# Staging the next tile's rows ahead of a group's projections instead of behind them

### What does this kernel compute?

```python
xn = layernorm(x)                        # over the 1024 channels
q, k, v = xn @ wq.T, xn @ wk.T, xn @ wv.T   # split into 16 heads of 64
qf, kf = elu(q) + 1, elu(k) + 1
kv    = einsum('bhsd,bhse->bhde', kf, v)    # summed over the whole sequence
denom = sum(qf * k_sum, -1) + 1e-6          # k_sum: kf summed over the sequence
attn  = (einsum('bhsd,bhde->bhse', qf, kv) / denom) @ wo.T + bo
xr, xk = mixes of xn with xn of the position before
ffn   = sigmoid(xr @ W_r.T) * (square(relu(xk @ W_k.T)) @ W_v.T)
return x + attn + ffn
```

### What was edited?

In the loop over groups, the call that stages a group of the next tile moves from behind `p1_proj` to ahead of it. `t_group` of the next group stays where it was, ahead of both. No instruction is added, dropped or resized.

```diff
             if gg + 1 < ngroups:
                 tj = (gg + 1) // GPT
                 evabs[gg + 1] = t_group(tj % 2, (gg + 1) % GPT, gg + 1)
+            if ti + 1 < ntiles:
+                do_stage(ti + 1, g_in)
             evAB = evabs.pop(gg)
             evac4 = evAB[1]
             p1_proj(q, evAB, g_in, gg)
-            if ti + 1 < ntiles:
-                do_stage(ti + 1, g_in)
             if prev is not None:
                 p1_kv(prev[0], prev[1], prev[2])
```

### What does the profiler show before the change?

The page is one execution under the profiler, slowest core; times in us unless marked ns, Lnnn a source line. Parts: engine busy times, 40 slices in busy tenths (PEclk is TensorE's granted clock), DMA queues, the critical chain, the costliest instruction groups (busy, mean ns, idle before and its releaser), DMA issues.

```text
span 2374.0 us, 26895 instructions; the slowest of 8 cores (2364.8 to 2374.0 us)
## 1 busy us (share of the span) xinstructions
PE 1864.7 (79%) x8919; PEld 820.5 (35%) x9092; DVE 1461.1 (62%) x2235; ACT 569.5 (24%) x1026; POOL 459.3 (19%) x395
## 2 busy tenths in 40 slices
PE   0008888878888678989889788898897988988977
PEld 0004444444444323333333233333332433323333
DVE  0015666666666658668577586685866856858663
ACT  0023334434434021221221212202122122021220
POOL 0000101010101104123132141230321412304123
PEclk9999999999999879899899898998998989989988
DMA  9992548522222202012021120211211212112111
GB/s 107 115 150 63 114 118 156 115 86 72 90 72 80 63 19 90 31 59 69 29 82 46 45 82 26 71 59 32 90 36 54 71 37 72 54 36 72 36 36 63
DMA packets 112522, 165.88 MB, mean 70 GB/s; under 512 B 66865, under 2 KB 83249, under 8 KB 111938
## 3 DMA queue, kind: packets, MB, share of 16 engines
q0 software_dynamic: 25136, 98.58, 16.4%
q1 hardware_dynamic: 87250, 65.57, 11.4%
HBM read 113.78 MB, written 65.01 MB: 75 GB/s over the span
## 4 chain that ended last, share of the span: by engine, by line
PE 40%; DVE 24%; issue 14%; ACT 11%; SPq 5%; DMA 3%; POOL 1%; DVEq 1%; ACTq 0%; POOLq 0%
PE B L586 11%; PE B L648 8%; PE B L659 8%; PE B L670 7%; SPq L445 5%; DVE aT L359 3%; DVE aT L559 3%; DVE rb L622 3%; ACT eT L562 3%; ACT xn_tm L248 3%; ACT xn_tm L245 3%; PE B L551 2%; DVE diffT L514 2%; DVE xk L523 2%; DMA wbf_wv<-wv 2%
## 5 line engine op out<-in xcount | busy, mean ns | idle before, releaser
L708 POOL TENSOR_TENSOR tt<-tt,x 128x1024 f32<-128x1024 f32 x64 | 165.8, 2590 | 841.5 <-DVE tt L694 834.6
L551 PE MATMUL B<-XF,WT_wq 128*128 128x512 bf16 x1002 | 239.0, 389 | 90.8 <-DVE qm L565 71.5
L339 PE MATMUL B<-WT_wk,XF 128*128 128x512 bf16 x962 | 234.6, 387 | 95.7 <-DVE kf_tm L366 95.2
L648 PE MATMUL B<-WT_wr,xr 128*128 128x512 bf16 x998 | 266.0, 411 | 2.2 <-issue 0.8
L586 PE MATMUL B<-xk,WT_wkf 128*128 128x512 bf16 x1002 | 250.6, 413 | 2.3 <-issue 1.1
L659 PE MATMUL B<-WT_wvf,k_act 128*128 128x512 bf16 x1004 | 251.3, 393 | 1.2 <-issue 0.2
L677 ACT ACTIVATE poolr<-B 128x512 f32<-128x512 f32 x128 | 76.4, 597 | 713.2 <-PE B L648 649.0
L349 PE MATMUL B<-WT_wv,XF 128*128 128x512 bf16 x1023 | 244.3, 382 | 0.1
L670 PE MATMUL B<-WT_wo,qm 128*128 128x512 bf16 x1009 | 240.7, 380 | 0.8
L519 DVE SCALAR_TENSOR_TENSOR xr<-diffT,mur_sb,XF 128x512 bf16<-128x512 f32 x128 | 208.1, 1626 | 13.9 <-DVE diffT L514 0.5
L704 POOL TENSOR_TENSOR x<-x,bo_bc 128x1024 f32<-128x1024 f32 x64 | 150.6, 2352 | 292.8 <-DMA x<-x 273.7
(11 more groups left out here) (70 smaller groups left out, 2152.9 us busy)
## 6 DMA issues: line engine op xcount, KB each, us to landing
x_tm<-x SPq DMA_DIRECT2D x64, 512.0 KB, 3.6
x<-x POOLq DMA_DIRECT2D x64, 512.0 KB, 4.9
y<-tt POOLq DMA_DIRECT2D x64, 512.0 KB, 3.0
xnt<-XF POOLq DMA_DIRECT2D x128, 128.0 KB, 2.7
XF<-xnt SPq DMA_DIRECT2D x112, 132.0 KB, 2.7
wbf_wk<-wk POOLq DMA_DIRECT2D x1, 2048.0 KB, 23.5
wbf_wv<-wv POOLq DMA_DIRECT2D x1, 2048.0 KB, 42.0
wbf_wq<-wq POOLq DMA_DIRECT2D x1, 2048.0 KB, 61.0
```

Source lines behind the costliest of these rows:

```text
L339: ev = E("pe", lambda e, q=q, c=c, g_in=g_in, h=h, kb=kb: e.matmul(PS[kb][:, :], XF[q][:, c, 16 + 128 * g_in:16 + 128 * g_in + 128], WT["w ...
L551: e.matmul(PS[bank][:, :], WT["wq"][:, c, dc * 128:(dc + 1) * 128], XF[q][:, c, 16:528], start=(c == 0), stop=(c == NCH - 1)),
L648: b_r=b_r: e.matmul(PS[b_r][:, :], xr[q][:, c, g_in * 128:(g_in + 1) * 128], WT["wr"][:, c, h * 512:(h + 1) * 512], start=(c == 0), stop=( ...
L708: ev_t4 = E("gps", lambda e, pa=pa: e.tensor_tensor(tt3[pa], tt3[pa], x2, ALU.add), waits=[h_t3[(ga, 0)], h_t3[(ga, 1)]], inc="gps", fwait ...
```

### What were the times without the change?

| what | before |
|---|---|
| device time, median of 2 runs | 2380.28 us (2380.03 to 2380.54) |
| the profiled execution: its time, its span | 2375.5 us, 2374.0 us |
| spans of the 8 cores | 2364.8 to 2374.0 us |
| TensorE matmul busy | 1864.7 us (79%) |
| VectorE busy | 1461.1 us (62%) |
| ScalarE busy | 569.5 us (24%) |
| GpSimd busy | 459.3 us (19%) |
| 250 to 330 us: PE, DVE, ACT busy of 80 us | 65.41, 49.40, 31.71 us |
| 700 to 780 us: PE, DVE, ACT busy of 80 us | 67.69, 49.73, 30.96 us |

### What was expected?

Phase 1 was taken as bound by a VectorE-ScalarE chain, not TensorE; 51 us from about 59 periods plus some 2 us at the sequence change gave 2380 - 53 = 2327 us, 2317 to 2343 in 8 of 10 cases.

### Did it help?

The changed kernel took 2336.3 us (median of 11 runs), the kernel before 2380.28 us (median of 10). The kernel became faster; whether by a little more or a little less than 2% this interval leaves open. The seven times of the change lie between 2324.87 and 2349.2 us. The two profiled executions took 2375.5 and 2325.15 us, 50.4 us apart.

What follows compares the result with a forecast made beforehand.

Steps and rivals of the forecast that it cites:

- The chain that sets the period: Phase 1: a chain alternating between VectorE and ScalarE, not TensorE, sets the group period of 9.76 us; new period 8.90 us.
- TensorE's own pace: Last groups of phase 1, which stage nothing: they follow each other every 7.99 us, the floor under the new period.
- The 0.86 us and the slot: VectorE: the XF copies leave the chain, 0.86 us, and fit its 0.99 us wait before st_mean, ending at about 642.85.
- The count of about 59 periods: Phase 1 loop: of 60 staged groups about 59 periods gain, 51 us in all.
- The 2 us at the change of sequence: Where the sequence changes: sum passes can run beside the extraction, some 2 us more gained.
- The way to a slower kernel, late x rows: SyncE queue: x loads late behind weight transposes, 16 us at each of five tiles, 80 us, time 2407 us.
- main term: Phase 1: about 59 periods shortened from 9.76 to 8.90 us, 51 us gained.

### Why was the prediction right, and which of its terms were not?

**The main cause.** The kernel became faster because the two copies of the transposed rows, on VectorE, no longer stand between the normalizing pass and the next eviction, but where VectorE waits for ScalarE's sum pass anyway. The period of a group fell from 9.76 to 8.90 us. With the staging moved but the copies put back behind it, the period was 9.76 us again and the kernel took 2376.64 us (ratio to the kernel before 0.9984); with the copies moved alone and the staging left behind the projection it was 8.90 us and 2325.37 us (0.9758). The change itself took 2331.17 us (0.9803), the kernel before 2379.56 us.

**The chain that sets the period: right.** The prediction read the loop as a ring of VectorE and ScalarE steps, with TensorE waiting at the end of each round. TensorE's wait for the eviction, 87.0 us between 250 and 850 us before, was 54.7 us after. TensorE's own pace, 7.99 us for a group, was read from two rows that do not match: at 792.03 us two matmuls of the group have already run, at 784.04 us none. The row before it in the same chain does match, and 784.04 - 776.04 = 8.00 us leaves the forecast as it was:

```profile
776.04 1.67 PE B L339 x7
```

It is the order on VectorE that counts, not its load: its busy time is unchanged (1461.1 and 1462.0 us). The Trainium skill ("Perfetto Trace Analysis", section "Identifying the Most-Contended Engine") advises to take the engine of highest occupancy first. No engine's work was cut here, so this case shows a gain of another kind. The section "Optimization Strategy" of the same page, to look for the gaps and for what ends them, fits: the gap of 0.99 us ahead of `st_mean` and the wait behind `kf_tm` named the two ends of the chain.

**The 0.86 us and the slot: right, and narrowly.** The copies were forecast to end 0.13 us before VectorE would have been let go by ScalarE. The distance from the last cast to `st_mean` stayed 1.67 us, so they are hidden whole; after the change they end at 644.80 us and `st_mean` starts at 644.93, so the same 0.13 us is all that is left of the slot.

**The count of about 59 periods: right, and the loop's start, which the sum left out, cost little.** The forecast counted about 59 periods that gain 0.86 us each. From group 1 on 58 did, and one more became a period without staging. At the start, the staging of group 4 now stands ahead of the first eviction, and its x rows come late, since their load is issued behind the transposed loads of the weights in the SyncE queue. The timeline at the start, before:

```profile
177.90 0.69 DVE L359 TENSOR_SCALAR aT<-B 128x512 f32<-128x512 f32 x1 [2.46 <-PE B L339]
```

and after:

```profile
170.02 3.33 SPq L445 DMA_TRANSPOSE WT_wv<-wbf_wv  x2
...
173.50 10.25 SPq L242 DMA_DIRECT2D x_tm<-x  x3
...
178.39 1.06 ACT L245 ACTIVATE xn_tm<-x_tm 128x1024 bf16<-128x1024 f32 x1 [4.50 <-DMA x_tm<-x]
...
183.26 0.68 DVE L359 TENSOR_SCALAR aT<-B 128x512 f32<-128x512 f32 x1
```

The first eviction waited for TensorE before, and for x rows and their staging after: it started 3.73 us behind the loop's first projection before (174.17 to 177.90 us) and 5.83 us after (177.43 to 183.26 us). The next period makes this good: it took 11.18 us before and 8.91 us after. So the first eviction of group 1 started 14.91 us behind the first projection before and 14.74 us after; that it came 3.1 us later on the clock (192.17 instead of 189.08 us) is the later first projection of this execution, ahead of which both programs stage and load alike. As a mean over the eight cores the distance is 14.25 us before and 14.80 us after, so in these executions the start cost about half a microsecond. With the copies moved and the staging left in place it is 13.48 us.

**The 2 us at the change of sequence: wrong.** The forecast was that the sum passes would run beside the extraction of the kv sums, and that this would save some 2 us. They do run beside it, but the copies of the next group now stand between the extraction and `st_mean`, and there no wait is left to hide them. Timeline of VectorE before (first two rows) and after, around that point:

```profile
493.06 0.68 DVE L359 TENSOR_SCALAR aT<-B 128x512 f32<-128x512 f32 x1
...
509.35 0.68 DVE L359 TENSOR_SCALAR aT<-B 128x512 f32<-128x512 f32 x1
```

```profile
471.45 0.68 DVE L359 TENSOR_SCALAR aT<-B 128x512 f32<-128x512 f32 x1
...
482.80 0.23 DVE L414 CAST kvblk<-B 64x64 bf16<-64x64 f32 x1
483.40 0.42 DVE L298 COPY XF<-B 128x512 bf16<-128x512 bf16 x1
483.93 0.42 DVE L301 COPY XF<-B 128x512 bf16<-128x512 bf16 x1
484.27 0.14 DVE L251 TENSOR_SCALAR st_mean<-st_xsum 128x1 f32<-128x1 f32 x1
...
486.65 0.68 DVE L359 TENSOR_SCALAR aT<-B 128x512 f32<-128x512 f32 x1
```

The extraction adds 16.29 - 9.76 = 6.53 us to a period before and 15.20 - 8.90 = 6.30 us after: 0.2 us are saved, not 2. With the staging moved and the copies left behind it the extraction added 15.34 - 9.76 = 5.58 us: running the sum passes beside it saves about 0.95 us, and the copies take most of that back.

**The way to a slower kernel, late x rows: real, and small.** The prediction feared that x rows stuck in the SyncE queue behind the weight transposes of phase 2 might cost 16 us at each of five tiles. One such meeting in the trace after:

```profile
299.56 17.55 SPq L202 DMA_TRANSPOSE WT_wo<-wbf_wo  x8
...
316.86 0.68 DVE L359 TENSOR_SCALAR aT<-B 128x512 f32<-128x512 f32 x1
317.26 18.75 SPq L242 DMA_DIRECT2D x_tm<-x  x4
...
321.72 1.06 ACT L245 ACTIVATE xn_tm<-x_tm 128x1024 bf16<-128x1024 f32 x1 [0.74 <-DMA x_tm<-x]
...
326.61 0.68 DVE L359 TENSOR_SCALAR aT<-B 128x512 f32<-128x512 f32 x1
```

Eight transposes held the queue for 17.55 us, and the load behind them made ScalarE wait 0.74 us; that period took 326.61 - 316.86 = 9.75 us. But x rows are asked for two groups ahead, and this covers nearly all of it. All periods of the staged part that are longer than the regular one, the change of sequence aside, add up to 4.9 us after, against 2.3 us before, on this core, and to some 5 to 8 us against 2 to 3 us on the eight; the longest wait for x rows in them was 1.47 us.

**The sum.** The forecast was a gain of 53 us and a time of 2327 us. Measured by the medians it was 48.4 us and 2331.17 us, by the mean of the eight profiled spans 48.0 us (2369.2 to 2321.2). The sum held because its main term did; what is missing are the 2 us at the change of sequence and the longer periods with late x rows, for which the sum had no term. On the profiled core, from the first eviction of group 1 to that of the last group, 49.0 us were gained: 58 x 0.86 = 49.9, and 9.76 - 8.00 = 1.8 for one period fewer that stages, and 0.2 at the change of sequence, less 4.9 - 2.3 = 2.6 for late rows and the like (49.3; the rest is rounding). The later start of this execution takes 3.1 back, so the last group's eviction came 46.0 us sooner (747.43 instead of 793.38 us). The span came out 50.5 us shorter (2374.0 to 2323.5), so 4.5 us more fell behind the last group on this core. Of these, 3.3 us lie in the read-back of the normalized rows at the start of phase 2: the chain waits for it 7.28 us before and 3.98 us after. That this is due to the change is not shown. Core 0 gained 42.7 us up to the last group and 46.0 us in all, core 3 46.5 and 42.1 us: what lies behind the last group differs from core to core in both directions by some 4 us. The cause of that stays open, and so does that of the spread of the times of the change from run to run, 2324.87 to 2349.2 us.

### What carries over to other kernels?

When two engines take turns in a ring and a third waits for the ring, look in it for work that nothing in the ring depends on, and put it, in the order of its own engine, where that engine waits anyway; the length of that wait is the most that can be hidden. Find out which of two neighbours in the order is to move: here the copies counted, and the move of the staging, which is what the edit seems to be about, brought nothing by itself: it gave back at the start of the loop (2.6 us with the copies behind it) what it saved at the change of sequence and at the end. Then check the loop's ends (start, change of sequence), where the wait that hides the work may not exist.

### What did the runs show of the hardware that was not expected?

In these traces a VectorE instruction costs a chain less or more than its own length, by what follows it. With one copy put back ahead of the eviction, the copy, recorded at 0.42 us (613.50 to 613.92 us), pushed the eviction back by 0.33 us: the eviction, which needs nothing of it, starts at 613.83 us, before the copy's end is recorded. The same kind of copy followed by one that the program lets wait for it on the same engine took 0.52 us from start to start (608.57 to 609.09 us). So the pair costs 0.52 + 0.34 = 0.86 us, which is not two equal halves. That the wait makes the difference is not tested by itself; no run took it out. The Trainium skill ("Perfetto Trace Analysis", section "DVE / Act Engine Instruction (TENSOR_ADD, Activation, etc)") states that the recorded end is when the last write is acknowledged, and that a semaphore takes time to spread after that. Both distances agree with it: the independent successor begins 0.09 us ahead of the recorded end, the dependent one 0.10 us behind it.
